# Differential attention layer: output product in high and low parts, two probability buffers moved

## What was changed

In the differential layer the attended values are stored as a float32r high part (ScalarE copy, as before one per step) and a low part (a new VectorE subtraction per step, `low_oT`, after `renormalise`). The output product sums three float32r products for each of four heads instead of one float32 product. The output weights are split too: high parts on ScalarE, low parts on VectorE, group by group in the first tile, beside the splits that are there already. High and low parts of the attended values fill the place of the late probability buffers, so these two (first probabilities of groups 2 and 3) move to spare columns of the value tile and to a tile made of the four former context buffers.

```diff
-            "wo": Weights(heads(b[:, 8192:12288])),
+            "wo": Weights(heads(b[:, 8192:12288]), heads(ra(6144, 10240)), heads(rb(8192, 12288))),
...
-    late = B.p_late.rearrange("p (b n) -> p b n", b=2)
+    by_head = lambda t: t.rearrange("p (b k) -> p b k", b=4)
+    late = [B.v[:, :, 3 * P:4 * P], by_head(B.ctx4[:, :])]
...
-        if not diff:
-            return B.p[:, h % 2, a, :]
-        if a == 1:
-            return B.p[:, h % 2, 1, :]
-        return B.p[:, h, 0, :] if h < 2 else late[:, h - 2, :]
+        if not diff or a == 1 or h < 2:
+            return by_head(B.p[:, h % 2, a, :])
+        return late[h - 2]
...
     def split_high(g):
-        if not diff:
-            nc.scalar.activation(W["wo"].hi[:, 4 * g:4 * g + 4, :], W["wo"].raw[:, 4 * g:4 * g + 4, :], ACT.Copy)
+        nc.scalar.activation(W["wo"].hi[:, 4 * g:4 * g + 4, :], W["wo"].raw[:, 4 * g:4 * g + 4, :], ACT.Copy)
...
     def split_low(dve, g):
-        if not diff:
-            nc.vector.tensor_tensor(W["wo"].lo[:, 4 * g:4 * g + 4, :], W["wo"].raw[:, 4 * g:4 * g + 4, :],
-                                    W["wo"].hi[:, 4 * g:4 * g + 4, :].bitcast(F32), ALU.subtract)
+        nc.vector.tensor_tensor(W["wo"].lo[:, 4 * g:4 * g + 4, :], W["wo"].raw[:, 4 * g:4 * g + 4, :],
+                                W["wo"].hi[:, 4 * g:4 * g + 4, :].bitcast(F32), ALU.subtract)
...
-                    if diff:
-                        for b in range(4):
-                            mm = nc.tensor.matmul(PY[:, 0:D], B.oT32[:, h % 2, b * P:(b + 1) * P], W["wo"].raw[:, h * 4 + b, :],
-                                                  start=(h == 0 and b == 0), stop=(h == N - 1 and b == 3), skip_group_check=True)
-                    else:
-                        mm = product(nc, PY[:, 0:D], [(parts(lambda t: t[:, h % 2, b * P:(b + 1) * P], B.oT),
-                                                       both(lambda t: t[:, h * 4 + b, :], W["wo"])) for b in range(4)],
-                                     first=(h == 0), last=(h == N - 1), skip_group_check=True)
+                    mm = product(nc, PY[:, 0:D], [(parts(lambda t: t[:, h % 2, b * P:(b + 1) * P], B.oT),
+                                                   both(lambda t: t[:, h * 4 + b, :], W["wo"])) for b in range(4)],
+                                 first=(h == 0), last=(h == N - 1), skip_group_check=True)
...
-                if diff:
-                    nc.scalar.activation(B.oT32[:, (g - j) % 2, :], PO[:, :], ACT.Copy).then_inc(oT_ready.sem, 1)
-                else:
-                    nc.scalar.activation(B.oT[0][:, (g - j) % 2, :], PO[:, :], ACT.Copy).then_inc(oT_high.sem, 1)
+                nc.scalar.activation(B.oT[0][:, (g - j) % 2, :], PO[:, :], ACT.Copy).then_inc(oT_high.sem, 1)
...
+            def low_oT(s, g, j):
+                dve.wait_ge(*oT_high(s - j + 1))
+                c = (g - j) % 2
+                nc.vector.tensor_tensor(B.oT[1][:, c, :], PO[:, :], B.oT[0][:, c, :].bitcast(F32),
+                                        ALU.subtract).then_inc(oT_ready.sem, 1)
...
                 if diff:
                     if on(4):
                         renormalise(s, g)
+                    if on(5):
+                        low_oT(s, g, 5)
...
-        B.cT, B.c = two("cT", P), two("c", P)
+        B.ctx4 = sb("ctx4", [P, 4 * P])
+        B.cT, B.c = (tuple(chip.over("ctx4", (2 * j + k) * P, P) for k in range(2)) for j in range(2))
...
-        B.p_late = B.qko[:, 6 * GW:8 * GW]
-        B.oT32 = B.qko[:, 4 * GW:6 * GW].rearrange("p (b n) -> p b n", b=2)
```

More of the change, by code:

```diff
@@ L1147, in turn_p @@
                     for b in range(4):
-                        mm = nc.tensor.transpose(PPT[:, b * P:(b + 1) * P], p_buf(h, a)[:, b * P:(b + 1) * P], ident[:, :])
+                        mm = nc.tensor.transpose(PPT[:, b * P:(b + 1) * P], p_buf(h, a)[:, b, :], ident[:, :])
                     mm.then_inc(p_turned.sem, 1)
@@ L1270, in exponentials @@
                         j = a * 4 + b
-                        e = nc.scalar.activation(p_buf(h, a)[:, b * P:(b + 1) * P], PSs[a][:, b * P:(b + 1) * P],
+                        e = nc.scalar.activation(p_buf(h, a)[:, b, :], PSs[a][:, b * P:(b + 1) * P],
                                                  ACT.Exp, bias=B.nm[:, j:j + 1], accum_out=B.sums[:, h, j:j + 1])
@@ L1280, in relu @@
                 for b in range(4):
-                    c = slice(b * P, (b + 1) * P)
-                    r = nc.scalar.activation(p_buf(h, 0)[:, c], p_buf(h, 1)[:, c], ACT.Relu, accum_out=B.dsum[:, b:b + 1])
+                    r = nc.scalar.activation(p_buf(h, 0)[:, b, :], p_buf(h, 1)[:, b, :], ACT.Relu, accum_out=B.dsum[:, b:b + 1])
                 r.then_inc(relued.sem, 1)
@@ L1459, in difference @@
                 for b in range(4):
-                    c = slice(b * P, (b + 1) * P)
-                    m = nc.vector.scalar_tensor_tensor(out=p_buf(h, 1)[:, c], in0=p_buf(h, 1)[:, c], scalar=B.c2[:, b:b + 1],
-                                                       in1=p_buf(h, 0)[:, c], op0=ALU.mult, op1=ALU.add)
+                    m = nc.vector.scalar_tensor_tensor(out=p_buf(h, 1)[:, b, :], in0=p_buf(h, 1)[:, b, :], scalar=B.c2[:, b:b + 1],
+                                                       in1=p_buf(h, 0)[:, b, :], op0=ALU.mult, op1=ALU.add)
                 m.then_inc(u_ready.sem, 1)
@@ L1472, in renormalise @@
                 dve.wait_ge(*div_ready(2 * (s - 4) + 2))
-                pn = p_buf(h, 0).rearrange("p (b k) -> p b k", b=4)
+                pn = p_buf(h, 0)
                 nc.vector.tensor_tensor(pn, pn, B.rs[:, 4:8].unsqueeze(2).broadcast_to([P, 4, P]),
@@ L1506, in step @@
                     if on(4):
-                        dve.wait_ge(*oT_high(s - 3))
-                        nc.vector.tensor_tensor(B.oT[1][:, g % 2, :], PO[:, :], B.oT[0][:, g % 2, :].bitcast(F32),
-                                                ALU.subtract).then_inc(oT_ready.sem, 1)
+                        low_oT(s, g, 4)
                     if on(5) and g == 0:
@@ L1619, in rope_attention @@
         nmax: 2 * G, exped: 2 * G, sums_inv: G, p_ready: G, pT_ready: G * halves, oT_ready: G, y_read: T + 1,
-        w_high: N, w_split: N,
+        w_high: N, w_split: N, oT_high: G,
     }
@@ L1627, in rope_attention @@
     else:
-        made.update({x_sq: T + 1, x_ms: T + 1, x_rs: T + 1, oT_high: G})
+        made.update({x_sq: T + 1, x_ms: T + 1, x_rs: T + 1})
     for signal, k in made.items():
```

## The program it belongs to

```python
# x: (16, 128, 256); 16 query heads of 128 = two halves of 64, 4 key/value heads
s1 = jnp.einsum('bhqd,bhkd->bhqk', q1, k1) * scale
s2 = jnp.einsum('bhqd,bhkd->bhqk', q2, k2) * scale
s1 = jnp.where(allowed[None, None], s1, NEG)
s2 = jnp.where(allowed[None, None], s2, NEG)
a1 = jax.nn.softmax(s1.astype(jnp.float32), axis=-1).astype(x.dtype)
a2 = jax.nn.softmax(s2.astype(jnp.float32), axis=-1).astype(x.dtype)
diff = jax.nn.relu(a1 - lam[None, :, None, None] * a2)
diff = diff / (jnp.sum(diff, axis=-1, keepdims=True) + 1e-06)
out = jnp.einsum('bhqk,bhkd->bhqd', diff, v)
out = out.transpose(0, 2, 1, 3).reshape(B, S, N_HEADS * HEAD_DIM)
return out @ Wo
```

## Baseline

| | us |
|---|---|
| time, median of 3 runs (lowest to highest) | 2787.84 (2787.48 to 2791.93) |
| the profiled execution's own time | 2787.38 |
| its span in the profile | 2785.6 |
| TensorE matmul busy | 2327.6 (84%) |
| VectorE busy | 1847.3 (66%) |
| ScalarE busy | 1645.5 (59%) |
| GpSimd busy | 876.3 (31%) |

### One profiled run, no edit

How to read it: one execution, slowest core, us unless ns; L and a number is a source line. 1 busy time by engine, 2 the same in 40 slices (tenths; PEclk the granted TensorE clock), 3 DMA queues, 4 the chain that set the end, 5 groups by cost and what they waited for, 6 DMA issues and landing times. The chain is left out here.

```text
span 2785.6 us, 56025 instructions
## 1 busy us (share of the span) xinstructions
PE 2327.6 (84%) x17626; PEld 2001.8 (72%) x17626; DVE 1847.3 (66%) x5088; ACT 1645.5 (59%) x5872; POOL 876.3 (31%) x1072
## 2 busy tenths in 40 slices
PE   2221499999979999999659994899999989999966
PEld 1010499999967888888439994688888879999844
DVE  3876466666667777777587774777777735555543
ACT  3221377777756666666417773788888845555521
POOL 0533333333322222222325553454455200000010
PEclk9555699999989999999859997999999999999988
DMA  5101300000000000000137774111111010000000
GB/s 217 38 21 56 111 5 4 6 4 6 4 1 1 0 0 0 0 0 0 70 119 260 251 246 133 18 18 18 17 17 17 2 39 6 6 6 6 2 0 30
DMA packets 64762, 122.04 MB, mean 44 GB/s; under 512 B 11085, under 2 KB 51312, under 8 KB 62520
## 3 DMA queue, kind: packets, MB, share of 16 engines
q0 software_dynamic: 23568, 63.85, 8.5%
q1 hardware_dynamic: 41128, 57.40, 5.9%
HBM read 99.65 MB, written 24.18 MB: 44 GB/s over the span
## 5 line engine op out<-in xcount | busy, mean ns | idle before, releaser
L1271 ACT ACTIVATE p<-bank,nm 128x128 f32<-128x128 f32 x896 | 317.6, 383 | 68.1 <-DVE nm L1437 68.1
L1589 POOL TENSOR_TENSOR work<-work 128x512 f32<-128x512 f32 x128 | 162.5, 1269 | 542.0 <-DVE work L1423 542.0
L476 PE MATMUL bank<-work,weights_a 128*128 128x128 f32 x2048 | 252.6, 277 | 1.2 <-ACT qko L610 0.7
L476 PEld LDWEIGHTS bank<-work,weights_a 128*128 128x128 f32 x2048 | 247.3, 194 | 7.6 <-ACT qko L610 0.9
L146 PE MATMUL bank<-weights_b_r,qko_r 128*128 128x256 f32 x1536 | 214.5, 289 | 0.0
L1437 DVE TENSOR_REDUCE nm<-bank 128x4 f32<-128x512 f32 x256 | 164.8, 685 | 62.5 <-PE bank L1118 62.5
L1271 ACT ACTIVATION_READ_ACCUMULATOR p<-bank,nm 128x1 f32 x896 | 198.9, 222 | 0.0
L146 PE MATMUL bank<-weights_b_r,xT_hi 128*128 128x256 f32 (+1 forms) x640 | 192.1, 337 | 0.9 <-ACT qko L1260 0.9
L146 PEld LDWEIGHTS bank<-weights_b_r,qko_r 128*128 128x128 f32 x1536 | 191.6, 190 | 0.5 <-DVE qko_r L740 0.4
L146 PE MATMUL bank<-weights_a_r,xT_hi 128*128 128x512 f32 (+1 forms) x384 | 154.6, 403 | 10.7 <-ACT qko L1260 4.6
L1118 PEld LDWEIGHTS bank<-qko 64*128 64x128 f32 x2048 | 124.3, 187 | 52.1 <-issue 50.8
(11 more groups left out here) (431 smaller groups left out, 6765.6 us busy)
## 6 DMA issues: line engine op xcount, KB each, us to landing
moe_out<-work SPq DMA_DIRECT2D x47, 256.0 KB, 2.9
weights_b<-l0a_wg_in SPq DMA_DIRECT2D x1, 2304.0 KB, 10.3
X<-x_in SPq DMA_DIRECT2D x1, 2048.0 KB, 17.5
weights_a<-l0x_wq_in SPq DMA_DIRECT2D x1, 2048.0 KB, 12.1
weights_a<-l0x_wo_in SPq DMA_DIRECT2D x2, 1024.0 KB, 19.0
work<-ctxT_in SPq DMA_DIRECT2D x32, 64.0 KB, 1.8
work<-ctx_in SPq DMA_DIRECT2D x32, 64.0 KB, 1.7
weights_b<-l0f_wq_in SPq DMA_DIRECT2D x1, 2048.0 KB, 8.7
```

Source lines behind the costliest of these rows:

```text
L476: mm = nc.tensor.matmul(PQ[:, b * P:(b + 1) * P], W["wq"].whole[:, t, c], B.xT32[:, t * P:(t + 1) * P], start=(t == 0), stop=(t == KT - 1))
L1271: e = nc.scalar.activation(p_buf(h, a)[:, b * P:(b + 1) * P], PSs[a][:, b * P:(b + 1) * P], ACT.Exp, bias=B.nm[:, j:j + 1], accum_out=B.su ...
L1589: nc.gpsimd.tensor_tensor(B.qr[:, :], B.t1[:, :], B.t2[:, :], ALU.add).then_inc(q_roped.sem, 1)
```

## A guess before measuring

The prediction took TensorE to bound the layer's steady part (matmuls 455.74 of 460 us). Sum: 2787.8 - 18.6 (TensorE) + 2 (VectorE) + 4 (first tile) = 2775 us, 8 in 10 between 2764 and 2786.

## Timing with the edit

The kernel needs nearly the same time, 0.16% more.

The changed kernel took 2791.89 us, median of 20 runs, against 2788.99 us for the kernel before in 20 runs: ratio 1.0016, 95% interval 1.0009 to 1.0023. The forecast was 2775. The medians lie 2.9 us apart and the means 4.5 (2793.30 and 2788.76), since of the 20 runs of the changed kernel 14 took 2789.0 to 2793.0 us at a mean granted clock of 0.915 to 0.917 and six 2797.0 to 2799.7 us at 0.911 to 0.913. TensorE has less to do and the layer is not shorter.

What follows compares the result with a forecast made beforehand.

Steps and rivals of the forecast that it cites:

- What TensorE saves per step should shorten the step, as long as the other engines keep up: In the layer's steady part, bound by TensorE, time saved on TensorE shortens each step: 18.6 us over 64 steps.
- The saving of 0.29 us per step: Output product on TensorE: eight float32 passes (1.73 us) replaced by twelve float32r products (about 1.44 us), 18.6 us over 64 steps.
- 2 us for VectorE in the steady steps: Steps with further VectorE work: the new 0.69 us subtraction per step adds 2 us in all, VectorE staying second.
- a VectorE that delays every step (2813 us): VectorE, close to full: each new 0.69 us less 0.29 saved lengthens all 64 steps, 26 us; slower given 0.10.
- 4 us for the splits in the first tile: First tile: output weights' splits on ScalarE and VectorE, three of four groups partly delaying the next projection, add 4 us.
- The moved buffers cost nothing: Late probability buffers moved to other places: no added time, 0 us.

## Afterwards

### Why the prediction was wrong

**The main cause.** The change does shorten TensorE's work, but in the steady steps a loop through ScalarE was just as long as that work, and this loop does not contain the output product. So the step stayed at 7.49 us, and TensorE waits for the copy of the turned keys instead. The splits of the output weights then cost 4.1 us in the first tile, and the time rose by 2.9 us between the medians (2788.99 to 2791.89), 4.5 between the means, where 13 less were forecast. The loop in the timeline of the kernel before (copy of the attended values, L1249, behind which ScalarE copies the values and takes eight exponentials; copy of the turned keys, L1260; key and value projection, L146, with its weight load, PEld; scores, L1118; attended values, L1131):

```profile
1990.67 0.60 ACT L1249 ACTIVATE qko<-bank 128x512 f32<-128x512 f32 x1 [0.65 <-PE bank L1131]
...
1994.07 0.34 ACT L1260 ACTIVATE qko<-bank 128x128 f32<-128x128 f32 x1
...
1994.52 0.19 PEld L146 LDWEIGHTS bank<-weights_a_r,xT_hi 128*128 128x128 f32 x1 [0.21 <-issue]
...
1994.57 0.33 PE L146 MATMUL bank<-weights_a_r,xT_hi 128*128 128x256 f32 x1
...
1995.87 1.16 PE L1118 MATMUL bank<-qko 64*128 64x128 f32 x16
...
1996.97 1.16 PE L1131 MATMUL bank<-pT,v 128*128 128x128 f32 x8
...
1998.16 0.60 ACT L1249 ACTIVATE qko<-bank 128x512 f32<-128x512 f32 x1 [1.62 <-PE bank L1131]
```

And in the changed kernel (the same steps at L1240, L1249, L146, L1115, L1128):

```profile
1988.52 0.60 ACT L1240 ACTIVATE qko_r<-bank 128x512 fp32r<-128x512 f32 x1 [1.23 <-PE bank L1128]
...
1991.91 0.34 ACT L1249 ACTIVATE qko<-bank 128x128 f32<-128x128 f32 x1
...
1992.40 0.36 PE L146 MATMUL bank<-weights_a_r,xT_hi 128*128 128x256 f32 x1
...
1993.72 1.16 PE L1115 MATMUL bank<-qko 64*128 64x128 f32 x16
...
1994.81 1.16 PE L1128 MATMUL bank<-pT,v 128*128 128x128 f32 x8
...
1996.01 0.60 ACT L1240 ACTIVATE qko_r<-bank 128x512 fp32r<-128x512 f32 x1 [0.65 <-PE bank L1128]
```

From start to start the links are 3.40, 0.50, 1.30, 1.10, 1.19 us before and 3.39, 0.49, 1.32, 1.09, 1.20 after: 7.49 us both times. That its links did not move when TensorE got faster elsewhere fits a loop that sets the step. ScalarE's idle time ahead of its copy (0.65 and 1.62 us in these two steps before) looks like room, but it lies in the loop: there ScalarE waits for TensorE, and some 4 us later TensorE waits for ScalarE. What TensorE saved turned up as idle time of the weight load ahead of the key and value projection. The group of these loads from 1800 to 2200 us, before:

```profile
L146 PEld LDWEIGHTS bank<-weights_a_r,xT_hi 128*128 128x128 f32 x212 | 39.9, 188 | 13.5 <-issue 11.2
```

and after:

```profile
L146 PEld LDWEIGHTS bank<-weights_a_r,xT_hi 128*128 128x128 f32 x212 | 39.9, 188 | 29.1 <-issue 26.9
```

That is 15.6 us more in some 53 steps, 0.29 per step, the size of the saving. The profile names no releaser for it ("issue"); that it is the keys' copy was shown by moving it. With that copy between the first and the second four exponentials the changed kernel took 2780.71 us, 11.2 less, and a steady tile of four steps (from one transpose of x to the next) 29.10 us instead of 30.16. The same group of weight loads then reads:

```profile
L146 PEld LDWEIGHTS bank<-weights_a_r,xT_hi 128*128 128x128 f32 x220 | 41.6, 189 | 4.4
```

Most of the idle time is gone (4.4 us are left). With the same move in the kernel before, a tile took 30.22 instead of 30.14 us: there TensorE's own work was the limit as well. Two limits of the same length stood side by side, and the change removed only one.

**"What TensorE saves per step should shorten the step, as long as the other engines keep up": wrong.** This is the step that failed. It rested on matmuls filling 455.74 of 460 us and on the other engines' busy sums. Busy sums answer whether an engine has time left, not whether a chain through several engines closes just in time: ScalarE was 82% busy (379.21 of 460 us) and yet in the loop. The full matmul row also hid that TensorE already waited a little: its weight load stood idle for 0.21 us ahead of the key and value projection while matmul records overlapped. The Trainium skill, Perfetto Trace Analysis, section Identifying the Most-Contended Engine, says that TensorE's matmul busy time is not a good measure of how close a kernel is to roofline, since pipelined matmuls look smaller in the trace, and judges headroom by the busy share of the weight loads and by the share of peak arithmetic. The trace agrees only in part: the loads filled 381.94 of those 460 us and showed the 0.21 us of waiting, but the rest of their room could not be had, for in the kernel before with the keys' copy moved, and that wait gone, a tile was no shorter (30.22 us against 30.14).

**The saving of 0.29 us per step: right, 0.28 measured.** With the keys copied early, so that TensorE's own work sets the step, a tile takes 30.22 us with the float32 product and 29.10 with the three float32r products. 1.73 us for the old product was read from the trace; the twelve new ones hold TensorE for 1.52 us up to the next transposes, not 1.44, and they also start a little sooner behind the attended values (0.92 us, from 1994.81 to 1995.73, where the old one started 0.99 us behind them).

**2 us for VectorE in the steady steps, and as the strongest rival a VectorE that delays every step (2813 us): both looked in the wrong place.** VectorE rose from 355.68 to 395.67 of 460 us and held nothing up: its new subtraction went into the 0.96 us that it had waited ahead of the rotary product. With the subtraction cut to 32 of 512 columns from the third tile on, a steady tile took 30.12 us, against 30.16 with all of it; and with all of it and the keys copied early it took 29.10.

**4 us for the splits in the first tile, which stand partly in the way of the next projection: right, 4.1 measured** (33.7 against 29.6 us). The place was argued; the size was taken and not added up from the splits (some 1.07 us of ScalarE and 1.39 of VectorE for each group), so that it came out so close is in part luck. With all splits of the output weights made before the first tile, under the wait for fetched rows, it took 30.0 us and the whole kernel 2788.86 us, level with the kernel before (0.9999, interval 0.9990 to 1.0008).

**The moved buffers cost nothing: right.** In the profile one exponential takes a mean of 380 and 384 ns into the two new places and 382 into the old.

### What to carry to other kernels

Before work is taken off the busiest engine in a pipeline, follow one chain around a whole period: from a copy on one engine through what waits for it to the same copy one step later. If those links add up to the period and the work to be removed is not among them, nothing is gained until the loop is cut, here by moving one small copy between two halves of other work. A new one-time preparation belongs where the kernel already waits, not in the filling pipeline.

### What the runs showed of the hardware

The sublayer behind this one has a stretch at its start that in some executions runs at a lower granted clock, though its work does not differ. The windows view from 2255 to 2265 and 2265 to 2275 us (busy PE, PEld, DVE, ACT, POOL; granted clock; DMA share; GB/s), for the kernel before:

```profile
2255.00:2265.00 10.00, 7.27 (x35) 5.91 (x33) 5.59 (x9) 5.71 (x10) 0.40 (x1) 1.00 0.03 9
2265.00:2275.00 10.00, 8.67 (x67) 7.63 (x67) 1.89 (x5) 3.19 (x11) 1.71 (x4) 1.00 0.44 139
```

and with the output weights split ahead:

```profile
2255.00:2265.00 10.00, 8.27 (x45) 7.10 (x43) 5.56 (x9) 6.18 (x11) 0.08 (x1) 1.00 0.00 0
2265.00:2275.00 10.00, 8.32 (x36) 7.65 (x37) 0.04 (x1) 1.04 (x3) 2.01 (x5) 0.52 0.47 146
```

In the second, TensorE did 36 matmuls from 2265 to 2275 us at a mean granted clock of 0.52, near the 1.2 GHz level, where the first did 67 at 2.4 GHz; ahead of it both were partly idle, with 8.27 and 7.27 of 10 us busy. From first to last start, the products of line 476 in that sublayer then take 360.8 us (2266.7 to 2627.5) instead of 357.0 (2265.0 to 2622.0). The profiled executions of the kernel before and of the changed one were free of it; those of all four experiments had it (359.8 to 360.9 us). That is 2.8 to 3.9 us which the layer's own times do not hold. In the profiled execution with the keys copied early the last transpose of x starts 17.6 us sooner than in that of the changed kernel (2201.7 and 2219.3), the last of these products only 12.3 us sooner (2615.1 and 2627.4); with VectorE relieved the one starts 0.5 us sooner (2218.8) and the other 3.4 us later (2630.8). So in the profiled executions 5.3 and 3.9 us were lost behind the last transpose of x, 3.9 of them in these products. How many of the timed runs had the stretch was not seen, and what decides on it was not settled.
